# Last experts begun with eleven whole units while the last batch is still on its way to them

### What does this kernel compute?

```python
attn = heads16(src) @ Wo + bo                       # 16 heads of 8 numbers, softmax
x = layer_norm(src + attn, ln1_g, ln1_b)
keys = (x @ router_w + router_b)[..., 0]
expert_idx = remainder(floor(keys).astype(int32), 4)
for e in range(4):                                  # each row takes the result of its own expert
    h = relu(x @ W1[e] + b1[e])                     # 128 -> 512
    y = h @ W2[e] + b2[e]                           # 512 -> 128
    ff_out += where(expert_idx == e, y, 0)
out = residual + layer_norm(x + ff_out, ln2_g, ln2_b)
```

### Which lines change?

The list of units is made in two goes. After seven batches the counts are rounded down, and eleven whole units of 256 rows are listed; after the eighth the rest is rounded up and fills the places 11 to 18. The last batch's chain leaves the tail of the heads and is done by the expert stage: its three steps on TensorE ahead of unit 0's products, its normalisation and router on VectorE ahead of unit 0's statistics, its ranks after unit 0's second product, its four dispatches between the first units on GpSimd. Router rounds come 5 to 7 steps earlier. Rows have six slots and not four, and a slot is reloaded once its unit's result is written in SBUF, as the residual is read from it. The second bias is added to the residual by GpSimd in the heads, batch by batch, and no more by VectorE per unit. The shift of unit u is computed one unit later, and the weights of every fourth unit lie in a buffer of the heads.

```diff
+WHOLE = (N - S) // (2 * P) - 3
+NR = 6
...
             if u >= STEPS:
-                tail = {STEPS + 3: ("BT", B - 1, 0), STEPS + 4: ("BT", B - 1, 1), STEPS + 5: ("AT", B - 1, 0),
-                        STEPS + 6: ("AT", B - 1, 1), STEPS + 7: ("WO", B - 1, 0), STEPS + 8: ("WO", B - 1, 1),
-                        STEPS + 9: ("RK", len(ROUNDS) - 1, 0)}
-                return [tail[u]] if u in tail else []
+                return []
...
-            if u % 32 == 31 and b in ROUND_OF:
+            if b in ROUND_OF and u % 32 == key_step(b) + 4:
                 at.append(("RK", ROUND_OF[b], 0))
...
+        def key_step(b):
+
+            return 20 if b == B - 1 else 22
...
-                if 32 <= u < STEPS and u % 32 == 27:
+                if 32 <= u < STEPS and u % 32 == key_step(u // 32):
                     key_sums(u // 32 - 1)
...
-            units_of_rows(bank[2 * (S_NO["RK", len(ROUNDS) - 1, 0] % 2)])
+                if u == STEPS - 32 + key_step(B - 1) + 4:
+                    unit_counts(bank[2 * (S_NO["RK", len(ROUNDS) - 2, 0] % 2)], False)
+                    unit_places(0, WHOLE, False)
...
+            def residual(b):
+
+                p.wait_ge(s["xn"], b + 1)
+                nc.gpsimd.tensor_tensor(x4(b), x4(b), R("b2").unsqueeze(1).broadcast_to([P, T, D]), ALU.add
+                                        ).then_inc(F["res"], 1)
+
...
+                if b == B - 1:
+                    dispatch((b - 3) // 2)
                 if b > 0:
                     norm1(b - 1)
+                    residual(b - 1)
...
+        def slot_of(u):
+
+            return vh[:, 0, 0:WP] if u % NX == 0 else wx[:, u % NX, :]
+
...
+            sp.wait_ge(M["pv"], 2 * (B - 1) * G * 4)
             weights(0, expert(0))
-            sp.wait_ge(F["off"], 1)
             at = place(0)
-            sp.wait_ge(F["disp"], 16 * NT)
+            sp.wait_ge(F["disp"], 16 * (NT - T))
             rows(0, at)
-            for u in range(1, NX):
+            for u in range(1, NR):
+                rows(u, place(u))
+            e = expert(1)
+            sp.wait_ge(M["pv"], 2 * B * G * 4)
+            weights(1, e)
+            for u in range(2, NX):
                 weights(u, expert(u))
-                rows(u, place(u))
             for u in range(NX, U1):
-                e, at = expert(u), place(u)
+                e = expert(u)
                 sp.wait_ge(s["pre"], u - NX + 1)
-                sp.wait_ge(s["ids"], u - NX + 1)
-                sp.wait_ge(s["xT_ps"], u - NX + 1)
-                rows(u, at)
                 sp.wait_ge(s["y_ps"], u - NX + 1)
                 weights(u, e)
+                r = u + NR - NX
+                if r == WHOLE:
+                    sp.wait_ge(F["off"], 2)
+                    sp.wait_ge(F["e_of"], 2)
+                    sp.wait_ge(F["disp"], 16 * NT)
+                if r < U1:
+                    at = place(r)
+                    sp.wait_ge(s["yo"], r - NR + 1)
+                    sp.wait_ge(s["ids"], r - NR + 1)
+                    rows(r, at)
...
+            pe.wait_ge(M["s_free"], len(S_NO))
+            results(0)
+            results(1)
+            turned_results()
             turn(0)
+            outputs()
             for u in range(U1 + 1):
...
+                if u == 1:
+                    rank_products(len(ROUNDS) - 1, bank[6]).then_inc(Z["ranks_ps"], 1)
...
-                nc.vector.tensor_tensor(bx[:, u % 4, :, :], rg[:, u % NX, :, D:2 * D],
-                                        R("b2").unsqueeze(1).broadcast_to([P, 2, D]), ALU.add)
...
+            results(0)
+            results(1)
             ahead(0)
+            outputs()
+            centred()
+            scaled()
+            keys()
+            choose(len(ROUNDS) - 1)
+            ahead(1)
             for u in range(U1 + 2):
-                if u + 1 < U1:
+                if 1 <= u < U1 - 1:
                     ahead(u + 1)
                 if u >= 2:
                     final(u - 2)
+                if 1 <= u <= U1:
+                    shift(u - 1)
+                if u == 0:
+                    v.wait_ge(Z["ranks_ps"], 1)
+                    place(len(ROUNDS) - 1, bank[6], Z["ranks"], 1)
+                if u == 3:
+                    unit_counts(bank[6], True)
+                if u == 5:
+                    unit_places(WHOLE, U1 - WHOLE, True)
                 if u < U1:
                     statistics(u)
-                    shift(u)
...
             numbers(0)
+            deviation1(p, B - 1)
             for u in range(U1 + 2):
                 if u + 1 < U1:
                     numbers(u + 1)
+                if u < T // 2:
+                    dispatch_tile((B - 1) * T + 2 * u)
+                    dispatch_tile((B - 1) * T + 2 * u + 1)
                 if u < U1:
                     deviation(u)
                 if u >= 2:
```

More of the change, by code:

```diff
@@ L182, in build @@
         pre = sb("pre", [P, 2, 2, D])
-        bx = sb("bx", [P, 4, 2, D])
         nmr = sb("nmr", [P, 2, 2])
@@ L941, in build, with rank_products @@
                 numbers[unit] = len(numbers)
+        def rank_products(r, x):
+            tiles = round_tiles(r)
+            n = tiles.stop - tiles.start
+            part = x[:, 0:n * E1].rearrange("p (t e) -> p t e", t=n)
+            nc.tensor.wait_ge(F["oh"], r + 1)
+            nc.tensor.wait_ge(F["ohs"], r + 1)
+            nc.tensor.matmul(part, C("tri"), oh[:, tiles, 0:E1], start=True, stop=False)
+            for t in range(n - 1):
+                nc.tensor.matmul(part[:, t + 1:, :], C("ones"),
+                                 oh[:, tiles.start + t, 0:E1].unsqueeze(1).broadcast_to([P, n - 1 - t, E1]),
+                                 start=False, stop=False, skip_group_check=True)
+            ins = nc.tensor.matmul(part, C("ones"), ohs[:, r, 0:E1].unsqueeze(1).broadcast_to([P, n, E1]),
+                                   start=False, stop=True)
+            if r < len(ROUNDS) - 2:
+                return ins
+            total = x[:, P:P + E1]
+            nc.tensor.matmul(total, C("ones"), ohs[:, r, 0:E1], start=True, stop=False)
+            for t in range(n):
+                ins = nc.tensor.matmul(total, C("ones"), oh[:, tiles.start + t, 0:E1],
+                                       start=False, stop=(t == n - 1))
+            return ins
         def heads_pe(pe):
@@ L1021, in do @@
                 elif kind == "RK":
[L1022 to L1039, removed]
+                    ins = rank_products(b, x)
                 elif kind == "BT":
@@ L1115, in heads_act, with router_dve, choose, place @@
                     pair_out((u - 18) // 16)
-                if 32 <= u < STEPS and u % 32 == 27:
+                if 32 <= u < STEPS and u % 32 == key_step(u // 32):
                     key_sums(u // 32 - 1)
+        def router_dve(v):
+            then = lines["vector"]
+            def choose(r):
+                part = round_tiles(r)
+                n = part.stop - part.start
+                key, keyf, gt, ef = (one[name][:, part] for name in ("key", "keyf", "gt", "ef"))
+                then(nc.vector.tensor_scalar(oni["key"][:, part], key, R("rb"), None, ALU.add))
+                then(nc.vector.tensor_copy(keyf, oni["key"][:, part]))
+                then(nc.vector.scalar_tensor_tensor(out=gt, in0=key, scalar=R("rb"), in1=keyf, op0=ALU.add, op1=ALU.is_lt))
+                then(nc.vector.tensor_tensor(oni["floor"][:, part], keyf, gt, ALU.subtract))
+                then(nc.vector.tensor_scalar(oni["e"][:, part], oni["floor"][:, part], E1 - 1, None, ALU.bitwise_and))
+                then(nc.vector.tensor_copy(ef, oni["e"][:, part]))
+                nc.vector.tensor_tensor(oh[:, part, 0:E1], R("iota")[:, 0:E1].unsqueeze(1).broadcast_to([P, n, E1]),
+                                        bcast(ef, E1), ALU.is_equal).then_inc(F["oh"], 1)
+            def place(r, x, freed, count):
+                part = round_tiles(r)
+                n = part.stop - part.start
+                ranks1 = x[:, 0:n * E1].rearrange("p (t e) -> p t e", t=n)
+                v.wait_ge(F["oh"], r + 1)
+                nc.vector.tensor_tensor(held[:, 0:n, :], ranks1, oh[:, part, 0:E1], ALU.mult).then_inc(freed, 1)
+                v.wait_ge(freed, count)
+                then(nc.vector.tensor_reduce(one["pos"][:, part], held[:, 0:n, :], AX, ALU.add))
+                nc.vector.scalar_tensor_tensor(out=slot_all[:, part], in0=one["ef"][:, part], scalar=float(REGION),
+                                               in1=one["pos"][:, part], op0=ALU.mult, op1=ALU.add).then_inc(F["slot"], 1)
+                then(nc.vector.tensor_reduce(ohsum[:, 0:E1], oh[:, part, 0:E1].rearrange("p t e -> p e t"), AX, ALU.add))
+                nc.vector.tensor_tensor(ohs[:, r + 1, 0:E1], ohs[:, r, 0:E1], ohsum[:, 0:E1], ALU.add
+                                        ).then_inc(F["ohs"], 1)
+            def unit_counts(x, last):
+                total = x[:, P:P + E1]
```

(178 more changed lines are left out.)

51 lines of the change are left out of this document (26 added, 25 removed).

### What does the profiler show before the change?

How to read it: one execution, slowest core, us unless ns; L and a number is a source line. 1 busy time by engine, 2 the same in 40 slices (tenths; PEclk the granted TensorE clock), 3 DMA queues, 4 the chain that set the end, 5 groups by cost and what they waited for, 6 DMA issues and landing times.

```text
span 816.3 us, 15717 instructions
## 1 busy us (share of the span) xinstructions
PE 689.8 (84%) x5688; PEld 418.0 (51%) x5688; DVE 581.1 (71%) x1338; ACT 489.0 (60%) x1071; POOL 390.1 (48%) x419
## 2 busy tenths in 40 slices
PE   3999996399659999699999989998999898189980
PEld 2767665399627777333434343433334233179970
DVE  3568877133246774889999999999999992537772
ACT  1645542133116565179898979987898887047650
POOL 4365876500168846240343528360836035217774
PEclk9999997699869999779999999999999999589995
DMA  5899000178311002003040405140323022278730
GB/s 169 318 421 417 32 27 21 38 210 220 107 33 29 14 8 52 7 16 64 15 66 8 72 8 85 47 66 14 65 67 62 12 14 79 62 238 249 253 118 21
DMA packets 82157, 78.11 MB, mean 96 GB/s; under 512 B 54805, under 2 KB 72334, under 8 KB 79648
## 3 DMA queue, kind: packets, MB, share of 16 engines
q1 hardware_dynamic: 76992, 66.22, 29.6%
q0 software_dynamic: 4800, 9.82, 3.7%
q10 hardware_dynamic: 288, 1.06, 0.4%
HBM read 33.95 MB, written 31.68 MB: 80 GB/s over the span
## 4 chain that ended last, share of the span: by engine, by line
PE 42%; DVE 32%; issue 12%; POOL 7%; ACT 3%; DMA 3%; POOLq 0%; SPq 0%; ACTq 0%; DVEq 0%
DVE qrows L1125 25%; PE psum L366 6%; PE psum L389 5%; PE psum L991 5%; PE psum L811 4%; PE psum L823 4%; POOL out L1559 3%; PE psum L977 3%; PE psum L376 3%; ACT shared L1078 2%; PE psum L1014 2%; PE psum L353 1%; POOL slots L722 1%; PE psum L321 1%; PE psum L1019 1%
## 5 line engine op out<-in xcount | busy, mean ns | idle before, releaser
L1125 DVE TENSOR_REDUCE qrows<-psum 128x2 f16<-128x1024 f32 x256 | 295.6, 1223 | 8.8 <-PE psum L966 7.6
L1078 ACT ACTIVATE shared<-psum 128x512 f32<-128x512 f32 x512 | 268.5, 602 | 45.9 <-PE psum L977 42.7
L991 PE MATMUL psum<-shared,vh 128*32 128x256 f32 x2048 | 164.1, 400 | 0.0
L977 PE MATMUL psum<-qs,ks 32*128 32x512 f16 x512 | 145.4, 393 | 3.4 <-ACT shared L1078 3.3
L966 PE MATMUL psum<-ks,qs 32*128 32x512 f16 x512 | 102.5, 401 | 12.5 <-DVE qrows L1125 11.5
L977 PEld LDWEIGHTS psum<-qs,ks 32*128 32x128 f16 x512 | 42.0, 91 | 110.5 <-ACT shared L1078 72.5
L483 ACT ACTIVATE pr<-psum,nmax 128x512 f32<-128x512 f32 x64 | 44.1, 689 | 69.1 <-DVE nmax L587 67.7
L389 PEld LDWEIGHTS psum<-vv,pr 128*128 128x128 f32 x512 | 65.6, 192 | 21.2 <-issue 20.3
L1296 POOL TENSOR_TENSOR qT<-qT,r_all 128x512 f32<-128x512 f32 x7 | 8.9, 1271 | 137.1 <-ACT qT L1084 137.1
L991 PEld LDWEIGHTS psum<-shared,vh 128*32 128x32 f32 x2048 | 43.1, 110 | 55.2 <-issue 40.1
L389 PE MATMUL psum<-vv,pr 128*128 128x128 f32 x512 | 67.7, 276 | 0.0
(11 more groups left out here) (231 smaller groups left out, 1249.2 us busy)
## 6 DMA issues: line engine op xcount, KB each, us to landing
shared<-experts SPq DMA_DIRECT2D x35, 578.0 KB, 4.8
slots<-rg SPq DMA_DIRECT2D x17, 1040.0 KB, 26.5
rg<-slots SPq DMA_DIRECT2D x19, 260.0 KB, 3.3
x_rows<-x SPq DMA_DIRECT2D x8, 256.0 KB, 2.9
slots<-rg SPq DMA_DIRECT2D x2, 1024.0 KB, 6.3
rg<-slots SPq DMA_DIRECT2D x16, 128.0 KB, 2.5
expert_rows<-yo SPq DMA_DIRECT2D x16, 128.0 KB, 4.1
slots<-x_rows,slot_all POOLq DMA_INDIRECT x64, 2.2
```

The costliest lines, as they stand in the source:

```text
L977: nc.tensor.matmul(x, ks[rows, n // G % 2, n % G, c, :], qs2[rows, n % 2, :], start=True, stop=True).then_inc(s["t_full"], 1)
L991: ins = nc.tensor.matmul(MIX[32 * j:32 * j + 32, part], vh[:, n // G % 2, at:at + 32], ptm[:, m % 4, j, part], start=(n % 2 == 0 and c == ...
L1078: ins = nc.scalar.activation(ptm[:, m % 4, k % 4, :], x, ACT.Exp, scale=SCALE_H)
L1125: return nc.vector.tensor_reduce(qrows[:, n // G % 2, n % G, t, 32 * j + 24:32 * j + 57:32], pair, AX, ALU.max, negate=True)
```

### How long did it take before?

| what | value |
|---|---|
| time, median of 3 runs | 816.41 us (813.75 to 817.22) |
| the profiled execution's own time | 818.2 us |
| its span in the trace | 816.3 us |
| busy share PE / DVE / ACT / POOL | 84% / 71% / 60% / 48% |
| 700 to 720 us: busy PE / DVE / ACT / POOL | 3.79 / 7.21 / 0.89 / 4.48 us |
| 740 to 760 us: busy PE / DVE / ACT / POOL | 20.00 / 14.66 / 13.97 / 15.68 us |
| 800 to 816 us: busy PE / DVE / ACT / POOL | 0.00 / 1.55 / 0.85 / 6.17 us |
| granted TensorE clock in these three stretches | 0.50 / 1.00 / 0.50 |

### What happened to the run time?

Faster: a run takes 1.3% less time than it did.

The changed kernel takes 807.07 us (median of 4 runs, 805.87 to 808.64) against 816.82 us before, a ratio of 0.987 with a 95% interval of 0.9837 to 0.9904. It is faster, by 1.3% and not by the 2.9% that were forecast, and the time lies outside the range.

A forecast was written before the change was run, and what follows sets the result against it. Limits named: the last batch's chain ahead of the first expert product, then VectorE's 4.00 us loop per unit. Sum: 816.4 - 20.8 (early start) - 2.5 (pitch) = 793 us, range 786 to 801.

The forecast's parts named there:

- the pitch: Last experts: row reloads waiting for results, weights queued behind and busy GpSimd keep it nearer 3.9 us; 2.5 us gain counted.
- closed ring: Last experts, way to slower: rows wait for results, weights for rows, results for weights; pitch 5.3 us, 819 us; slower 0.03.
- The early start: Ahead of the last experts: eleven units listed from seven batches let the first expert product start near 696.5, 21 us earlier.
- VectorE's loop of 4.00 us: Last experts: VectorE's closed loop sets the 4.00 us pitch; without bx and with the power wait moved, about 2.8 us.
- the 5 us from which the 2.5 was taken: Last experts: TensorE's 3.73 us becomes the next limit, 0.27 us on 18 pitches, 5 us, of which half is counted.
- this tail stays: Behind the last unit: no change in time, since its six scattered writes are the same.
- The second bias on GpSimd and the earlier router rounds: In the heads: both should stay under VectorE's row maxima.

### Why was the prediction too high in the gain?

The direction was right: the last experts start earlier, and the kernel is faster by 1.3%, where 2.9% was forecast. The main cause of what is missing from the forecast 793 us is one wait. A reload of a unit's rows now waits for a finished result, as the residual is read from the row slot by the last addition. On SyncE's queue the next weights stand behind that reload and go out at least 4.0 us after their slot is free. So the units follow each other every 4.56 us instead of every 3.8. With the residual copied out of the slot and the queue's order kept, the kernel took 795.17 us, with the row loads moved behind the next weights 797.55, against 807.07 and 806.58 for the changed kernel.

- **The step that failed is the pitch**, the time from one unit's first product to the next one's. It was said that row reloads behind a finished result, with weights behind them that need 4.7 us to land, keep the pitch "nearer 3.9", which left 2.5 us of gain. The wait was named, and even its closed ring, as the strongest way to a slower kernel, at 5.3 us a unit; but the sum didn't work out its size. The rows of before hold the slack: from the freed slot to the first product that needs the weights there are two pitches of TensorE, 7.5 us, and landing takes 4.7 us (5.1 in the trace after), which leaves 2.4 to 2.8 us, and 4.0 us of delay don't fit. They also hold the ring: from a unit's first product to the end of the second product of the unit before it 3.9 us, VectorE's sum, statistics and result 2.6, a row load issued ahead of the weights 1.2, landing 4.7. That makes 12.4 us for the three units that a turn moves on, an estimate of 4.1 us a unit. The four turns in the trace after took 12.7 to 14.9 us, 4.47 a unit; the longest had a transfer of 6.4 us in it.
- **The early start was right, with some luck in the number.** The forecast was 21 us: the first expert product at 696.5 us, 5.5 us behind the heads' last copy (otm, 691.04 before). It came at 694.74, 22.6 us earlier than before; but it took 6.4 us from the copy, and the copy itself began 2.7 us earlier (688.32), which was not forecast. In six traces of the changed kernel and its variants the first product came 6.3 to 6.7 us behind the copy, where it took 26.3 before, so the change itself is worth 19.5 to 19.9 us. When the heads end differs by execution: the copy began at 688.1 to 697.5 us, and the first product at 694.4 to 704.2.
- **What set the pitch before was only half right.** VectorE's loop of 4.00 us was taken as the limit from the start. The trace before has TensorE at 3.73 us up to the unit that begins at 767.19 and at 4.00 only from 771.10 on, when VectorE's lag had reached it; from unit 4 to unit 18 only 1.3 us were there to be gained, not the 5 us from which the 2.5 was taken. What the shorter VectorE loop gave is seen behind the last unit: the last sum (yr) started 4.6 us after TensorE's end before (797.30 and 792.66) and 0.9 us after it now (785.23 and 784.35), and the span behind unit 18's first product is 3.3 us shorter. With the row loads moved, where TensorE kept 3.74 us, it is 2.9 us shorter. The forecast said that this tail stays.
- **A term was left out at the start.** Unit 1 waited 4.46 us for weights that were issued at 695.71, behind six row loads that took SyncE 1.15 us each, and ran its first product at half clock, 3.75 us. From unit 0 to unit 4 this cost 4.1 us against the kernel before. It is the price of heads that end early: both traces whose last copy came by 688.4 us took 20.4 to 20.6 us from unit 0 to unit 4, and all four with a later copy 16.2, two of them with the six row loads still ahead of the weights. So unit 4 began at 715.11 after a copy at 688.32, and at 717.10 after one at 694.22. With these weights issued earlier the time didn't fall (810.5 us alone; 797.27 with the row loads moved, against 797.55 without), but both of those traces had a later copy, so what this order is worth when the heads end early is not shown.
- **The other parts came as forecast.** The second bias on GpSimd and the earlier router rounds cost nothing that shows: from the second layer's first copy otm to the twelfth the heads took 232.9 us before and 232.8 after. With the row wait taken away the units run at TensorE's own 3.74 to 3.76 us.

That the kernel with the residual copied out comes within 2 us of the forecast is partly luck: its trace has 22.9 us won at the start, 4.4 lost up to unit 4, 0.9 won in the pitch after it and 2.8 behind unit 18's first product, where 20.8 and 2.5 were forecast.

### What carries over to other kernels?

When a buffer slot is freed later than before, look at what stands behind its reload on the same queue: a transfer that waits holds up every later one, also those that are ready. Count the slack of those from rows, slot freed to first use less landing time, and compare it with the new delay. Then follow the wait round: if the held transfer feeds the work that the wait is for, add up one turn and divide by the units that it moves on. If it doesn't fit, either copy the late operand out of the slot, which here took VectorE 0.3 us a unit and cost the kernel nothing that shows, or issue the waiting transfer last.

### What did the runs show of the hardware that was not expected?

The granted clock of TensorE at the end of the heads differs between executions of the same instructions. The view of windows for TensorE, 680 to 684 us (us, busy us and instructions, granted clock, DMA share, GB/s), of the changed kernel's first trace and then of the run with later row loads, whose work up to there is the same:

```profile
680.00:684.00 4.00, 4.00 (x42) 1.00 0.18 67
```

```profile
680.00:684.00 4.00, 4.00 (x33) 0.50 0.11 37
```

Both had the engine busy for 3.50 of the 4 us before at a clock of 1.00 and 0.99. At 0.50, the 1.2 GHz level, eight products of the attention's mix take 1.08 us and not 0.64, and in the run with later row loads this lasted until after 690 us, so that its unit 0 began at 700.94. The price is nearly the same each time: from the heads' last copy (otm) but one to the last it was 16.0 us in the three traces whose clock held until then, and 21.0 to 21.1 in the three where it fell, one of them a second execution of the changed kernel itself. The Trainium skill, "TensorE: Matmul & The Clock Gate", section "HAM oscillation — how this bites in real kernels", tells of a clock that falls when the engine waits for transfers. The fall at 680 us doesn't look like that kind, as the engine was busy for 3.50 of the 4 us ahead of it; what decides it there no run here shows. In the changed kernel's first trace the low clock came later, from about 700 to 706 us, in and behind the wait of unit 1.
